# A transformer layer on one core: fills, loads and casts of the prologue in another order and on other queues

## The edit

Fills of VectorE (`qs[0]`) and of the start of GpSimd's program move on GpSimd to step -3, behind the first inverse root, or to step -2, behind the root for the key latents. SyncE loads x in halves (first batch, second batch) and takes over `w_kcv` from ScalarE's queue; ScalarE's first wait is for `w_qkv` alone. ScalarE's casts of the identity, of the query content weights and of the mask move from slot 1 of step -2 to slots 3, 5 and 6. VectorE makes the key content weights before the query ones and has a wait of its own for the rope table.

```diff
 # SyncE
-sp.dma_start(x2[:, 0:4, :], x_v[:, 0:4, :]).then_inc(x_first, 16)
-for dst, src in ((wqkv[:, :], w_qkv), (ident[:, :], c_ident)):
-    sp.dma_start(dst, src).then_inc(first_loaded, 16)
+sp.dma_start(x2[:, 0:2, :], x_v[:, 0:2, :]).then_inc(x_first, 16)
+sp.dma_start(wqkv[:, :], w_qkv).then_inc(wqkv_in, 16)
+sp.dma_start(ident[:, :], c_ident).then_inc(first_loaded, 16)
 sp.dma_start(raw[:, 0:1024], w_k).then_inc(wk_in, 16)
 for i in range(2):
     sp.dma_start(raw[64 * i:64 * i + 64, 1024:], w_q).then_inc(wq_in, 16)
-for dst, src in ((rope[:, :, :], c_rope), (maskf[:, :], c_mask)):
-    sp.dma_start(dst, src).then_inc(loaded, 16)
+for i in range(4):
+    sp.dma_start(craw[32 * i:32 * i + 32, 1:3, :], w_kcv).then_inc(few_loaded, 16)
+sp.dma_start(x2[:, 2:4, :], x_v[:, 2:4, :]).then_inc(x_second, 16)
+sp.dma_start(rope[:, :, :], c_rope).then_inc(rope_in, 16)
+sp.dma_start(maskf[:, :], c_mask).then_inc(loaded, 16)
 # GpSimd
-    (all fills, then the ones of vp, then md, ahead of the steps)
+    fill(fills[0:5], 0)                        # power, zeros of vp
...
-                    if k == -2:
-                        pool.wait_ge(cast, 3)
-                        pool.memset(differ[0:1, 0:127], -1.0).then_inc(zeroed, 1)
-                        pool.memset(pairs(ks[1]), MINUS_ONES).then_inc(filled_late, 1)
-                        pool.memset(pairs(qs[1]), 0.0).then_inc(filled_late, 1)
-                        pool.wait_ge(filled_late, 2)
...
                         if s == 4 and has[2]:
                             inverse_root(rkv, skv, skv_ready, rkv_ready, k + 3)
+                        if s == 4 and k == -2:
+                            pool.wait_ge(cast, 3)
+                            fill([(differ[0:1, 0:127], -1.0)] + one, 9)
                         if s == 6 and has[3]:
                             inverse_root(rstd, var, var_ready, rstd1_ready, k + 4)
+                        if s == 6 and k == -3:
+                            fill(fills[5:], 5)
+                            pool.memset(md[:, HALF_E:], 0.0).then_inc(d_filled, 1)
+                            pool.wait_ge(d_filled, 1)
+                            pool.memset(pairs(ks[1]), MINUS_ONES).then_inc(filled_late, 1)
+                            pool.memset(pairs(qs[1]), 0.0).then_inc(filled_late, 1)
+                            pool.memset(pairs(qs[0]), 0.0).then_inc(filled_late, 1)
+                            pool.wait_ge(filled_late, 3)
 # ScalarE
-for i in range(4):
-    act.dma_start(craw[32 * i:32 * i + 32, 1:3, :], w_kcv).then_inc(few_loaded, 16)
-act.wait_ge(first_loaded, 32)
+act.wait_ge(wqkv_in, 16)
...
                 def prepare():                 # slot 1 of step -2
                     act.wait_ge(wq_in, 32)
                     act.activation(wqh, raw[:, 1024:], ACT.Copy).then_inc(wq_cast, 1)
+                def casts():                   # slot 3, behind the squares of the latents
                     (ident16, identb, differ)
+                def queries_content():         # slot 5, behind kvn
                     (wqch)
+                def masks():                   # slot 6, behind lkv
                     (mask)
 # VectorE
 dve.memset(pairs(ks[0]), MINUS_ONES).then_inc(filled, 1)
-dve.memset(pairs(qs[0]), 0.0).then_inc(filled, 1)
...
                         if s == 5 and k == -2:
+                            keys_content()
                             queries_content()
-                            keys_content()
...
                         if k == -2 and s == 1:
                             rotary_weights()
+                            dve.wait_ge(rope_in, 16)
```

More of the change, by code:

```diff
@@ L231, in attention_and_dispatch @@
         filled_late = sem("late_stacks_filled")
+        rope_in = sem("rope_in")
+        wqkv_in, x_second = sem("wqkv_in"), sem("x_second")
         wk_in, wk_cast, wk_ready = sem("wk_in"), sem("wk_cast"), sem("wk_ready")
@@ L321, in slot @@
             return s + 1 if (k, s) >= WITH[1] else s
-        LOADS = 6
+        LOADS = 5
         STACKED = 16 * 12
@@ L435, in step @@
                         if k == -1:
-                            sp.wait_ge(filled, 2)
-                            sp.wait_ge(filled_late, 2)
+                            sp.wait_ge(filled, 1)
+                            sp.wait_ge(filled_late, 3)
                         wait(sp, st_done, 8 * (k - 1) + 4)
@@ L471, in _, with fill @@
                          (last[:, 127:], 1.0), (xn2[:, :, D:], 1.0)]
[L472 to L479, removed]
+                one = [(vp[p][:, :, c, :, 16 * c + 8:16 * c + 16], 1.0)
+                       for p in range(2) for c in range(2)]
+                def fill(places, first):
+                    for n, (place, value) in enumerate(places):
+                        pool.memset(place, value).then_inc(zeroed, 1)
+                        pool.wait_ge(zeroed, first + n + 1)
+                fill(fills[0:5], 0)
                 def tile(u):
@@ L584, in prepare @@
                     act.activation(wqh, raw[:, 1024:], ACT.Copy).then_inc(wq_cast, 1)
+                def casts():
+                    act.wait_ge(first_loaded, 16)
                     act.activation(ident16[:, :], ident[:, :], ACT.Copy).then_inc(cast, 1)
@@ L703, in step @@
                             ins.then_inc(ssum_ready, 1)
+                        if s == 3 and k == -2:
+                            casts()
                         if s == slot(k, 4) and has[-2]:
@@ L716, in step @@
                             ins.then_inc(kvn_ready, 1)
+                        if s == 5 and k == -2:
+                            queries_content()
                         if s == 5 and has[1]:
@@ L723, in step @@
                                            ACT.Copy).then_inc(kvh_ready, 1)
+                        if s == 6 and k == -2:
+                            masks()
                         if s == slot(k, 6) and has[-2]:
@@ L824, in queries_content @@
                     dve.wait_ge(loaded, 16 * LOADS)
-                    dve.wait_ge(cast, 7)
+                    dve.wait_ge(cast, 5)
                     for c in range(2):
@@ L995, in step @@
                         if s == 5 and has[3]:
-                            if k + 3 < 2:
+                            if k == -3:
                                 dve.wait_ge(x_first, 16)
+                            elif k == -2:
+                                dve.wait_ge(x_second, 16)
                             else:
@@ L1335, in step @@
                                       stop=True).then_inc(phi_ps, 1)
-                pe.wait_ge(first_loaded, 32)
+                pe.wait_ge(first_loaded, 16)
                 steps(step)
```

## What the kernel has to compute

```python
h = layernorm(x)
kv_c = rmsnorm(h @ W_kv) * g_kv                # rank 32
q_c = h @ W_q                                  # rank 64
k = concat(kv_c @ W_kdec, rope(h @ W_krope))   # 16 heads of 8 + 32
q = concat(q_c @ W_qdec, rope(q_c @ W_qrope))
x = x + softmax(causal(q k^T / sqrt(40))) @ (kv_c @ W_vdec) @ W_o
h = layernorm(x)
logits = h @ phi_w.T + phi_b                   # 64 experts x 32 slots
D = softmax over the slots, C = softmax over the experts
slots = D^T h;  Y = tanh(layernorm(slots)) @ expert_w + expert_b
x = x + C @ Y
```

## The kernel as it stood

| what | before |
|---|---|
| time, median of 3 (lowest to highest) | 909.77 us (909.43 to 911.34) |
| the profiled execution, its own time | 907.59 us |
| its span | 905.8 us |
| mean granted clock of TensorE | 0.986 |
| busy PE / DVE / ACT / POOL, share of the span | 94% / 84% / 49% / 46% |
| first 10 us, busy PE / DVE / ACT / POOL | 0.66 / 5.23 / 3.92 / 4.61 us |
| 10 to 20 us, busy PE / DVE / ACT / POOL | 6.69 / 8.25 / 4.21 / 4.46 us |
| 20 to 30 us, busy PE / DVE / ACT / POOL | 7.42 / 4.73 / 3.83 / 7.83 us |

### Its profile

How to read it: one execution, slowest core, us unless ns; L and a number is a source line. 1 busy time by engine, 2 the same in 40 slices (tenths; PEclk the granted TensorE clock), 3 DMA queues, 4 the chain that set the end, 5 groups by cost and what they waited for, 6 DMA issues and landing times. The chain is left out here.

```text
span 905.8 us, 17379 instructions
## 1 busy us (share of the span) xinstructions
PE 848.2 (94%) x6404; PEld 616.5 (68%) x6404; DVE 761.3 (84%) x1068; ACT 440.3 (49%) x891; POOL 416.0 (46%) x409
## 2 busy tenths in 40 slices
PE   3888999999999999979999999999999999999987
PEld 3766888888888887556666666666566676667743
DVE  7566888888888888449999999999868888898884
ACT  3445666666666666453333333333464444453410
POOL 4757777788788888334555555555400000000000
PEclk9988999999999999999999999999999999999999
DMA  6456544554554555300350000000000000000000
GB/s 170 136 150 183 154 146 150 155 150 146 151 151 147 152 156 160 112 20 1 106 132 1 0 1 1 1 0 1 1 2 0 12 1 12 12 12 0 12 12 24
DMA packets 50990, 66.46 MB, mean 73 GB/s; under 512 B 6745, under 2 KB 39865, under 8 KB 50777
## 3 DMA queue, kind: packets, MB, share of 16 engines
q1 hardware_dynamic: 50010, 65.08, 24.6%
q10 hardware_dynamic: 896, 0.26, 0.2%
HBM read 42.12 MB, written 23.07 MB: 72 GB/s over the span
## 5 line engine op out<-in xcount | busy, mean ns | idle before, releaser
L485 POOL TENSOR_TENSOR e<-e,rden_d 128x1024 f32<-128x1024 f32 x64 | 122.6, 1915 | 119.3 <-DVE rden_d L842 119.3
L624 ACT ACTIVATE pt<-score 128x768 f32<-128x768 f32 x128 | 103.5, 809 | 97.5 <-PE score L1173 87.2
L907 DVE TENSOR_REDUCE mx<-score 128x6 f16<-128x768 f32 x128 | 122.5, 957 | 21.9 <-PE score L1189 21.8
L1118 PE MATMUL sums<-e,xn 128*128 128x512 f32 x256 | 121.1, 594 | 1.1 <-DVE raw L878 0.8
L502 POOL TENSOR_SCALAR_AFFINE_SELECT pt<-pt 128x512 f32<-128x512 f32 x128 | 80.8, 637 | 74.9 <-ACT pt L624 74.9
L924 DVE TENSOR_TENSOR prod<-sums,rope 128x512 f32<-128x512 f32 x128 | 87.8, 686 | 31.2 <-PE sums L1158 30.3
L607 ACT ACTIVATE e<-score 128x1024 f32<-128x1024 f32 x64 | 65.5, 1023 | 98.7 <-PE score L1103 98.7
L1185 PE MATMUL score<-mask,identb 128*128 128x256 bf16 x256 | 72.1, 282 | 14.4 <-DVE mx L907 8.3
L847 DVE TENSOR_REDUCE md<-score 128x32 f32<-128x1024 f32 x64 | 78.3, 1223 | 4.8 <-PE score L1094 4.5
L511 POOL TENSOR_TENSOR rot<-prod 128x512 f32<-128x512 f32 x64 | 81.6, 1275 | 1.2 <-DVE prod L924 1.2
L1189 PE MATMUL score<-ks,qs 120*128 120x128 f16 x768 | 80.3, 221 | 0.0
(11 more groups left out here) (228 smaller groups left out, 2052.2 us busy)
## 6 DMA issues: line engine op xcount, KB each, us to landing
ks<-rope_d SPq DMA_DIRECT2D x96, 128.0 KB
qs<-rope_d SPq DMA_DIRECT2D x96, 128.0 KB
rope_d<-rh SPq DMA_DIRECT2D x64, 128.0 KB
rope_d<-rl SPq DMA_DIRECT2D x64, 128.0 KB
ks<-content_d SPq DMA_DIRECT2D x96, 32.0 KB
qs<-content_d SPq DMA_DIRECT2D x96, 32.0 KB
content_d<-ch SPq DMA_DIRECT2D x16, 128.0 KB, 3.4
content_d<-cl SPq DMA_DIRECT2D x16, 128.0 KB, 5.0
```

The lines of the kernel that those rows point to most:

```text
L485: pool.tensor_tensor(w, w, rden_d[:, u % 2, :].unsqueeze(2) .broadcast_to([128, HALF_E, SLOTS]), ALU.mult).then_inc(scaled, 1)
L624: act.activation(pt[:, (u // 2) % 2, at:at + 2, :], score[:, 0:2, 0:384], ACT.Exp, scale=SCALE).then_inc(exp_done, 1)
L907: dve.tensor_reduce(mx[:, half, :, at:at + 3:2].rearrange("p b e -> p e b"), score[:, 2:4, 0:384].rearrange("p e (b t) -> p e b t", b=3), ...
L1118: ins = pe.matmul(sums[:, 512 * j:512 * j + 512], xn2[:, v, 0:D], e[:, (u - 3) % 4, 512 * j:512 * j + 512], start=(v == 0), stop=(v == TIL ...
```

## Forecast, written ahead of the run

The change was taken to act in the first 20 us, bound by single-instruction handoffs between engines: 1.0, 0.9 and 1.3 us sum to some 3.2, less 0.6 for waits; 909.8 - 2.6 = 907.2 us, range 905.3 to 909.6.

## On the chip

New time over old: 0.9957, so close to no change.

| what | before | after |
|---|---|---|
| time, median (lowest to highest) of 14 runs each, taken side by side | 909.13 us (905.87 to 911.79) | 904.94 us (901.39 to 907.60) |
| ratio, 95% interval | | 0.9957 (0.9942 to 0.9972) |
| the profiled execution, its own time and span | 907.59, 905.8 us | 906.43, 904.6 us |
| mean granted clock of TensorE | 0.986 | 0.984 |
| busy PE / DVE / ACT / POOL, first 10 us | 0.66 / 5.23 / 3.92 / 4.61 us | 1.93 / 4.76 / 4.98 / 7.89 us |

The changed kernel is faster by 4.2 us between the medians, and by 3.9 us by the ratio (2.5 to 5.3 us by its interval). The two traced executions differ by only 1.2 us: the one of before is among its kernel's faster ones, the one of after among its slower ones.

What follows compares the result with a forecast made beforehand.

Steps and rivals of the forecast that it cites:

- the 0.6 us that it took off: Prologue: 0.6 us subtracted from the gain for waits that the rope table, behind more loads, and the late query cast may bring.
- the 1.0 us for the earlier loads: Start of the prologue: rotary key weights, with 256 KB less ahead, land about 1.0 us sooner, and ScalarE's first long cast with them.
- The casts no longer stand between TensorE's latents and ScalarE's read of them: Prologue: TensorE finished the latents at 12.25 us, ScalarE read them only at 13.20; moving the casts away gains 0.9 us.
- The little addition of epsilon (skv) waits beside a fill of GpSimd: Prologue, VectorE: skv took 1.47 us beside GpSimd's fill, later instances 0.17; with fills before 12 us, 1.3 us more goes.
- The loop keeps the lead: Loop after the first scores: it is periodic and should keep the prologue's lead, 2.6 us in the forecast.
- The way to the other side that the prediction named: Prologue: fills delay VectorE's rotary weight subtractions, changed transfer and clock-drop phase costs another microsecond; 911 us, chance of slower 0.10.

## Afterwards

### Why the prediction was too cautious

The main cause of the measured gain, 4.2 us between the medians (ratio 0.9957, 0.9942 to 0.9972), is that the prologue hands its first batch on 3.49 us earlier: VectorE's second rotation starts at 15.46 us instead of 18.95, and TensorE's first scores at 34.76 instead of 38.15. When the changed kernel was started late by idle fills, so that this rotation came at 20.04 us, the gain was gone (0.9997, 0.9973 to 1.0020). And what follows the rotation did not get shorter: from its start to the end of the span it is 886.9 and 890.7 us in two traces of the kernel before, 889.1 in that of the changed one, and 886.3 to 888.7 in five other variants. A smaller share that comes from the new order in the loop itself stays open, since the two intervals are about 3 and 4 us wide.

The prediction gave 907.2 us with a range from 905.3, and the median is 904.94, just below. The direction and the path were right, but two terms of its sum were mis-sized: the 0.6 us that it took off, and the 1.0 us for the earlier loads. With the 3.49 us of the trace in place of its 2.6 it would have said 906.3 us, which is inside its range. The rest of the miss is no step of the kernel: the prediction started from 909.8 us, a median of 3 runs, where 14 runs gave 909.13; and 0.7 us between the lead and the difference of the medians has no row. Its steps one by one:

- **The first long cast of ScalarE waits for the rotary key weights, and with 256 KB less ahead of them comes 1.0 us earlier.** It came 1.41 us earlier, at 6.90 instead of 8.31, and 1.68 us earlier than in a second trace of the kernel before (8.58); the term was too small by 0.4 us or more. The weights landed 5.8 to 6.5 us behind their issue in the five traces with the old loads, and 4.1 to 4.6 us behind it in the three with the new ones. Half of the 256 KB had not been ahead of them: the content weights were issued on ScalarE's queue from 2.77 us on, the rotary key weights at 2.30. What each half is worth was not tried apart. With the loads of before in the changed kernel the cast starts at 8.16, waiting for the weights; with the fill back on VectorE it starts at 8.07, waiting for nobody. The start is the later of the two, and each of the changes alone moved it by at most 0.24 us against the first trace of before, 0.51 against the second.
- **The casts no longer stand between TensorE's latents and ScalarE's read of them: 0.9 us.** Moving them, on top of the moved fills, brought the second rotation from 18.22 to 17.31 us, 0.91 us. The size was right. Not seen: the small casts stood behind the rotary query weights' cast, which waited for its load (10.42 us in one trace of before, 11.05 in another), and GpSimd's two late fills waited for the third small cast. So in the kernel before an earlier read of the latents alone would have met skv's wait for the fills; the 0.9 us counts because the fills moved too. This is argued from the rows; the casts were not moved alone.
- **The little addition of epsilon (skv) waits beside a fill of GpSimd: 1.3 us.** Moving the fills alone shortened the way from ScalarE's read of the latents to the root of the key latents from 2.90 to 1.61 us. Right: from skv to the second rotation VectorE works without a wait in the kernel before (rows below), so there the end of skv counts. The root stood behind both fills in GpSimd's own program, which ended at 15.93 us, so it would have waited for them even with a short skv; it isn't on the way to this rotation, and what it would have held up later was not tried apart. By the Trainium skill, PSUM — Partial Sum Buffer, section Engine vs sequencer instructions, the queues of ScalarE, VectorE and GpSimd are strict FIFO; the trace agrees, the root starts at 16.10, right behind the fills, and in the changed kernel at 12.53, right behind skv.
- **0.6 us taken off for waits on the rope table and on the late query cast.** This step failed. In the changed kernel VectorE takes up the latents at 11.75 us after a wait for ScalarE's squares (0.60 us) and none for a load, and the query weights' low part follows the keys' work at 15.11, 0.7 us after ScalarE's cast had ended. From the end of skv to the rotation it is 3.08 us instead of 3.00, so 0.08 us came off: the sum had been 3.2, the lead was 3.49, and the forecast used 2.6.
- **The loop keeps the lead.** It does on average, as far as the intervals tell, but not within one pair of executions: their lead was 3.39 us at the first scores, 5.32 at batch 6, 2.71 at the start of the combination and 1.2 at the end. In the last step a single wait for TensorE was 3.67 us instead of 2.11, in a stretch with a granted clock of 0.96 against 1.00.

Read off the two traces, the lead of 3.49 us is 1.41 us up to the first long cast, 0.91 from it to ScalarE's read of the latents (3.98 us instead of 4.89), 1.25 from there to the end of skv (1.50 instead of 2.75), less 0.08 from there to the rotation.

These rows are of the kernel before: the GpSimd instruction ahead of the late fills with its wait for the third small cast, and VectorE between skv and the second rotation (18.95 us). Then the load of the rotary key weights before and after (KB, us from issue to landing):

```profile
12.13 0.19 POOL L524 MEMSET differ<- 1x127 f32 x1 [5.08 <-ACT differ L588]
...
15.99 0.69 DVE L924 TENSOR_TENSOR prod<-sums,rope 128x512 f32<-128x512 f32 x1
...
16.60 0.42 DVE L827 TENSOR_TENSOR wqcl<-prod,wqch 128x64 fp32r<-128x64 f32 x2
...
16.93 0.77 DVE L805 TENSOR_SCALAR prod<-prod,gain 128x64 f32<-128x64 f32 x4
...
17.74 0.29 DVE L808 CAST wkcv<-prod 128x256 fp32r<-128x256 f32 x1
...
18.07 0.85 DVE L810 TENSOR_TENSOR wkcv<-prod,wkcv 32x256 fp32r<-32x256 f32 x2
```

```profile
raw<-in_w_k SPq DMA_DIRECT2D x1, 512.0 KB, 6.0
```

```profile
raw<-in_w_k SPq DMA_DIRECT2D x1, 512.0 KB, 4.6
```

The 0.7 us between the lead and the medians are inside the interval (2.5 to 5.3 us). The first trace of the kernel before had landings on the early side: in the second one the rotation starts at 19.58 us, 4.12 us behind that of the changed kernel. The way to the other side that the prediction named, fills holding up VectorE's subtractions of the rotary weights beside them, did not occur: these took 1.22 and 1.23 us beside the fills, and 1.22 us in the kernel before with no fill beside it. The Trainium skill, SBUF — State Buffer, section Who interferes with whom, says that a VectorE instruction with two SBUF inputs contends with a GpSimd instruction that reads SBUF, not with one that only writes it; the trace agrees.

### What to carry to other kernels

Price a prologue from the start of one late instruction that every part must pass, and split the way to it at the waits that ended last; a start that waits for the later of two things moves only when both do. Don't take a margin for waits that no row shows off the sum, but put it into the range. Start the forecast from the median of many runs, not of three. Where executions scatter by more than the change is worth, let an early row of several traces price it, and the median of many runs confirm it.

### What the runs showed of the hardware that was not expected

- A tiny VectorE instruction beside a GpSimd fill can take as long as the fill still does: skv, 128x2, took 1.47 and 1.67 us where it ended within 0.05 us of the fill, and 0.17 us in each kernel with the fills elsewhere. The statistics' shift (nb, 128x2) took 1.23 us beside GpSimd's sum of a rotation. The Trainium skill, SBUF — State Buffer, section Who interferes with whom, says that `tensor_scalar` can take the pair of ports that VectorE shares with GpSimd, and that the engine which comes second then waits for the whole instruction of the other; skv's rows agree. VectorE's `tensor_tensor` of 128x1024 did not wait beside such fills (1.22 us).
- The landing of the same first loads scattered from trace to trace: the wait for the rotary key weights ended at 8.16 to 8.86 us in five traces with the old loads, that for the query weights at 10.42 to 11.21.
- On VectorE a fill row of 1.76 us is followed by the next fill only 2.01 to 2.23 us after its own start, but by another kind of instruction after 1.79 to 1.81. Therefore three idle fills delayed the statistics by 5.56 us and not by the 4.4 that their rows add up to.
